# Inverse roots of all layer norms but the first as a power on GpSimd

## What was changed

A new constant tile `root` holds -0.5 and is set once at the start. In norms 1, 2 and 3, VectorE still takes `bn_aggr`, then signals GpSimd and waits. GpSimd adds epsilon, raises to the power -0.5, multiplies the mean by -1 and by the root, and signals; VectorE and ScalarE go on from there. The fourteen instructions of VectorE's `inverse_root` remain for norm 0 alone. In GpSimd's stream the blocks of norms 1 and 2 get places 10 and 42; both blocks of norm 3 stand ahead of both bias adds of L763.

```diff
+        root = sb("root", [P, NT])
...
+        ln_mean = by_norm("ln_mean", 1)
...
+            pool.memset(root[:, :], -0.5).then_inc(ev("root_set"), 1)
...
+            def inverse_root(n, h):
+
+                rows = half_tiles(h)
+                var, less_mean, r = norm[:, 0, rows], norm[:, 5, rows], norm[:, 4, rows]
+                pool.wait_ge(ln_mean[n][h].sem, ln_mean[n][h].at(1))
+                own_step("pool", pool, pool.tensor_scalar(var, mv[:, rows, 1], LN_EPS, None, ALU.add))
+                own_step("pool", pool, pool.tensor_tensor(r, var, root[:, rows], ALU.pow))
+                own_step("pool", pool, pool.tensor_scalar(less_mean, mv[:, rows, 0], -1.0, None, ALU.mult))
+                ln_ready[n][h].step(pool.tensor_tensor(less_mean, less_mean, r, ALU.mult))
+
+            pool.wait_ge(ev("root_set"), 1)
+
             def steps(h):
+                yield place(h, 10)
+                inverse_root(1, h)
                 yield place(h, 20)
...
+                yield place(h, 42)
+                inverse_root(2, h)
...
+            for h in range(NH):
+                inverse_root(3, h)
             for h in range(NH):
                 pool.wait_ge(ln_hT[3][h].sem, ln_hT[3][h].at(CT))
...
             def norm_half(n, h):
                 for i in range(h * TH, (h + 1) * TH):
                     last = V.bn_aggr(mv[:, i], bn[:, i])
-                own_(last)
-                inverse_root(ln_ready[n][h], half_tiles(h), own_)
+                ln_mean[n][h].step(last)
+                wait(ln_ready[n][h], 1)
```

## The computation

```python
def _layernorm(x, axis=-1, eps=1e-05):
    m = jnp.mean(x, axis=axis, keepdims=True)
    v = jnp.var(x, axis=axis, keepdims=True)
    return (x - m) / jnp.sqrt(v + eps)

h = _layernorm(x) * (1 + ca) + sa;  x = x + ga * attention(h)         # norm 0
h = _layernorm(x) * (1 + cb) + sb;  x = x + gb * small_mlp(h)         # norm 1
# second block, with its own sa, ca, ga, sb, cb, gb
h = _layernorm(x) * (1 + ca) + sa;  x = x + ga * state_space(h)       # norm 2
h = _layernorm(x) * (1 + cb) + sb;  x = x + gb * butterfly_mlp(h)     # norm 3
```

## Where the time went without the edit

| | |
|---|---|
| median of 3 runs | 613.31 us (611.72 to 615.01) |
| profiled execution, its own time | 614.78 us |
| span of its slowest core (core 4) | 613.0 us |
| TensorE matmul busy | 500.8 us (82%) |
| VectorE busy | 424.6 us (69%) |
| GpSimd busy | 297.2 us (48%) |
| ScalarE busy | 286.4 us (47%) |
| chain that ended last | TensorE 51%, VectorE 23%, issue 11%, GpSimd 7% |
| TensorE's granted clock, mean | 0.930 |

### One profiled run, no edit

The page is one execution under the profiler, slowest core; times in us unless marked ns, Lnnn a source line. Parts: engine busy times, 40 slices in busy tenths (PEclk is TensorE's granted clock), DMA queues, the critical chain, the costliest instruction groups (busy, mean ns, idle before and its releaser), DMA issues.

```text
span 613.0 us, 9390 instructions; the slowest of 8 cores (605.6 to 613.0 us)
## 1 busy us (share of the span) xinstructions
PE 500.8 (82%) x3736; PEld 329.7 (54%) x3736; DVE 424.6 (69%) x701; ACT 286.4 (47%) x364; POOL 297.2 (48%) x212
## 2 busy tenths in 40 slices
PE   2999798999899998997998586556665665889997
PEld 2857666555556776663443254343443434574486
DVE  4267396989896344467757999999999999363011
ACT  0323013444335768645554655566556555546300
POOL 1000313999995001001001999999999999203000
PEclk9999597999899999997999868899888888899999
DMA  8964774200000000000000221111111110000001
GB/s 213 245 212 143 219 228 133 68 4 2 3 2 3 4 2 2 2 2 0 2 1 36 68 69 36 35 56 47 35 38 65 35 35 1 0 1 1 0 23 46
DMA packets 19889, 32.45 MB, mean 53 GB/s; under 512 B 4259, under 2 KB 12963, under 8 KB 19843
## 3 DMA queue, kind: packets, MB, share of 16 engines
q1 hardware_dynamic: 18614, 30.73, 17.1%
q10 hardware_dynamic: 1232, 1.12, 0.5%
HBM read 24.25 MB, written 1.21 MB: 42 GB/s over the span
## 4 chain that ended last, share of the span: by engine, by line
PE 51%; DVE 23%; issue 11%; POOL 7%; ACT 3%; DMA 3%; SPq 2%; DVEq 0%; ACTq 0%
DVE slots L1183 6%; PE PS L1602 5%; PE PS L1558 5%; POOL arena L753 5%; PE PS L1867 5%; PE PS L1857 4%; DVE arena L1354 4%; PE PS L1571 4%; DVE arena L1342 4%; PE PS L1817 3%; PE PS L1465 3%; PE PS L1415 3%; PE PS L1842 2%; POOL arena L742 2%; DMA arena<-in_WqT 2%
## 5 line engine op out<-in xcount | busy, mean ns | idle before, releaser
L753 POOL TENSOR_TENSOR arena<-arena 128x1024 f32<-128x1024 f32 x64 | 150.6, 2384 | 49.3 <-DMA arena<-b_d 49.3
L1817 PE MATMUL PS<-ident,arena 128*128 128x128 f32 x448 | 78.0, 305 | 69.1 <-DVE arena L1342 58.9
L1354 DVE TENSOR_TENSOR_SCAN arena<-PS,arena 128x1024 f32<-128x1024 f32 x56 | 127.3, 2278 | 0.5 <-ACT PS L961 0.5
L1817 PEld LDWEIGHTS PS<-ident,arena 128*128 128x128 f32 x448 | 57.7, 157 | 106.3 <-DVE arena L1342 45.2
L1183 DVE TENSOR_REDUCE slots<-PS 128x1 f32<-128x512 f32 (+3 forms) x152 | 93.2, 659 | 22.6 <-PE PS L1561 20.8
L934 ACT ACTIVATE arena<-PS 128x1024 f32<-128x1024 f32 x72 | 73.6, 1024 | 72.8 <-PE PS L1571 56.1
L961 ACT ACTIVATE PS<-arena,a_neg 128x1024 f32<-128x1024 f32 x64 | 71.4, 1115 | 10.7 <-DVE arena L1354 9.2
L1558 PE MATMUL PS<-arena 96*128 96x512 bf16 (+3 forms) x192 | 60.8, 354 | 7.6 <-DMA arena<-arena 2.8
L1571 PE MATMUL PS<-arena 99*128 99x128 bf16 x576 | 56.2, 221 | 0.0
L1602 PE MATMUL PS<-arena 128*32 128x128 f32 x1152 | 51.5, 282 | 0.0
L1342 DVE SCALAR_TENSOR_TENSOR arena<-PS,c_t,arena 128x512 f32<-128x512 f32 x64 | 46.6, 728 | 3.7 <-PE PS L1817 3.5
(11 more groups left out here) (230 smaller groups left out, 919.0 us busy)
## 6 DMA issues: line engine op xcount, KB each, us to landing
arena<-b_d SPq DMA_DIRECT2D x16, 512.0 KB, 3.7
arena<-arena SPq DMA_DIRECT2D x22, 192.0 KB
arena<-arena SPq DMA_DIRECT2D x22, 64.0 KB
z_first<-in_x SPq DMA_DIRECT2D x2, 512.0 KB, 7.2
arena<-in_WqT SPq DMA_DIRECT2D x1, 1024.0 KB, 12.8
arena<-in_WkT SPq DMA_DIRECT2D x1, 1024.0 KB, 15.2
w_in<-in_WvT SPq DMA_DIRECT2D x1, 1024.0 KB, 16.9
X<-in_L_ffn_W_expT SPq DMA_DIRECT2D x1, 1024.0 KB, 11.0
```

The lines of the kernel that those rows point to most:

```text
L753: u_ready.step(pool.tensor_tensor(u_r[n % URING], dtx[:, d], bb[(s + 1) % 2], ALU.mult))
L1354: h_ready.step(V.tensor_tensor_scan(h_r[n % HRING], a_psum[n % 2], u_r[n % URING], 0.0, ALU.mult, ALU.add))
L1817: last = tr(PS[:, TURN_BANKS[n % len(TURN_BANKS)], d * P:(d + 1) * P], h_r[(s * DTL + d) % HRING][:, i * P:(i + 1) * P], ident[:, :])
```

## Forecast, written ahead of the run

TensorE was taken to wait for normalized tiles behind VectorE's inverse root. Gains of 1.2 + 1.2 + 1.0 = 3.4 us, less a little given back, made 613.3 - 3.1 = 610.2 us, range 606.0 to 618.0.

## Timing with the edit

Faster: a run takes 0.53% less time than it did.

| | before | after |
|---|---|---|
| median of 20 runs each | 613.96 us | 610.97 us |
| ratio of after to before | | 0.9947, 95% interval 0.9928 to 0.9967 |
| profiled execution, its own time | 614.78 us | 611.85 us |
| span of its slowest core | 613.0 us (core 4) | 610.1 us (core 0) |

The page of the kernel after says what moved in sum: VectorE is busy 414.6 us in place of 424.6 with 84 instructions fewer, GpSimd 307.3 in place of 297.2 us.

A forecast was written before the change was run, and what follows sets the result against it.

The forecast's parts named there:

- Norm 3: Norm 3's two blocks: half 0 to give the full 1.2 us; half 1, with norm 2's half 1, 1.0 us together.
- What bounds the kernel there: Norms 1 to 3: TensorE waits for turned tiles, which wait for VectorE's inverse root, 2.6 us each, six times.
- The old block: VectorE's inverse root, first to last instruction: 2.6 us, six times, always at about that length.
- The cost of the new block: Four GpSimd instructions and two handovers per block: about 1.4 us, 1.2 us shorter than before.
- The power: GpSimd's power instruction in each block: no row, taken as 0.5 us, two and a half 128x4 multiplies.
- The other three instructions: GpSimd's add and two multiplies in each block: 0.6 us, from 199 ns for a 128x4 multiply.
- the gaps and handovers: Between instructions and engines in each new block: estimated at 0.3 us in all.
- Which blocks pay: Of six blocks, two give 1.2 us each, two give 1.0 us together, the two earlier ones nothing: 3.4 us.
- The first, at 226 us: Earlier block at 226 us: TensorE has attention work in hand, so nothing was counted.
- The one at 256 us: Earlier block at 256 us: TensorE has attention work in hand, so nothing was counted.
- the moved bias add: GpSimd's bias add beside norm 3's later root: now stands behind the root, within the same 0.64 us of slack.
- The rival: A 4 us power makes each block 4.9 us, the time about 625 us; slower by over 0.5% had chance 0.22.

## Afterwards

### Why the prediction held in its time, and where its sum failed

The kernel was forecast at 610.2 us and took 610.97, a gain of 3.0 us (ratio 0.9947, interval 0.9928 to 0.9967) where 3.1 were forecast. The sum came out by terms that missed in both directions.

**The main cause** is that the short chain from a norm's statistics to its first normalized tile, here called a block, is 0.49 us shorter in four of six places, all on TensorE's path, and that with shorter blocks TensorE's clock no longer falls just ahead of the scan. Three of these blocks lie ahead of the scan and give 1.4 us (94.7 to 93.3 us between the first bias add of norm 1 and the last copy of `c_t`). The absent fall gives 1.9 us more (188.7 to 186.8 us from there to the last scan), on the six cores of eight that had it. Norm 3 gives back 0.2 us net. The sum is about 3.1 us. The other two cores, the slowest among them, had lost 1.3 to 1.4 us to a longer or a further fall elsewhere, and from norm 1 to the last product they gained 2.0 and 2.4 us, where the others gained 2.8 to 3.2. It is the length that does it and not the engine: with the root left on VectorE and one Newton step fewer (a block of 1.98 us) the kernel's ratio to before was 0.9894 (interval 0.9788 to 1.0000, which just reaches 1), and its stretch from norm 1 to the last product took 380 us, against 384 before and 381 with the change. With the root on GpSimd and two idle instructions put in (a block of 2.69 us) it took the time of before (ratio 0.9995, interval 0.9947 to 1.0043), and that stretch 386 us, 1.5 of the added 1.8 us behind the scan.

**What bounds the kernel there** was read rightly: TensorE waits for the normalized tiles that it has to turn, and they wait for the root. The old block was put at 2.6 us from its first to its last root instruction, always at about that length; it is 2.57 us from the statistics to the first normalized tile, and 3.04 us in norm 3's half 1 on seven cores of eight.

**The cost of the new block was the step that failed.** The power was put at 0.5 us, by analogy with a small multiply, for want of a row. It takes 1.04 us, five times the 0.20 us of a multiply of the same 128x4 tile. The other three instructions take 0.67 us together (0.6 was forecast) and the gaps and handovers 2.08 - 1.04 - 0.67 = 0.37 us (0.3 forecast). So the block is 2.08 us and not 1.4, and each is worth 0.49 us and not 1.2; most of the miss is the power's 0.54 us.

**Which blocks pay** was half right. The first, at 226 us, gives nothing, as forecast: the stretch behind it takes 8.9 us before and after. The one at 256 us was counted as nothing and does pay: it belongs to the three behind the 1.4 us. Behind it the next block's statistics start 49.9 us after the first norm statistics of norm 1, where they started 50.4 us after them before. TensorE had other work in hand there, but its order is fixed and its later work is held back in turn.

**Norm 3** was to give 1.2 us in half 0 and part of 1.0 us in half 1. Half 0 gave 0.5 us. For half 1 the forecast read 0.64 us of TensorE's idle time as slack to be won. Those were its weight loads'; its matmuls ran on without a gap there before, so nearly nothing was to be won. The forecast also took the moved bias add, which then stands behind the root, as touching no more than that slack. It starts 0.08 us ahead of VectorE's two normalizing instructions and stretches them from 0.73 to 2.73 us. With the bias adds held back until those had ended, the stretch from the last output product of the scan stage to the last expansion product took 28.2 us in place of 29.3, against 28.4 before. With norm 3 alone on GpSimd the kernel was not faster (ratio 0.9982, interval 0.9943 to 1.0021), and with norms 1 and 2 alone it had all of the gain (0.9922, interval 0.9880 to 0.9963).

**TensorE's clock** was not in the sum at all, and it is the largest single term. Before, six cores of eight had a granted clock of 0.59 to 0.60, nearly all at 1.2 GHz in place of 2.4, in the 8 us behind the last copy of `c_t`, and two products of the step size took 2.07 us in place of 1.12. Over all traces, kernels with blocks of 2.57 us or more ahead of the scan had that fall on 13 cores of 24, kernels with 1.98 or 2.08 us on none of 32; on one core of each group the granted clock was 0.85 or 0.86 in those 8 us, with no longer stretch, and these are not counted. The place of the first fall does not explain this: among cores whose opening was not slowed and whose clock first fell 53.4 to 54.4 us behind the start of norm 1's first statistics, the second fall came on 10 of 10 with the longer blocks and on none of 18 with the shorter. The Trainium skill, in "TensorE: Matmul & The Clock Gate", Part 1, says that the clock is set by how busy the array has been of late; the trace agrees as far as both falls follow stretches in which TensorE had waited. The waiting alone does not tell: on core 0, in the 6 us ahead of the place of this fall, TensorE was busy 0.81, 1.98 and 1.68 us in steps of 2 us before, with a fall behind them, and 0.81, 1.97 and 1.68 us with the change, with none. So that shorter blocks and the absent fall go together is shown, and by what path the one brings the other stays open: no run moved the fall and nothing else. Open too is why, of the twelve cores with the longer blocks and a slowed opening only three had it.

**The rival**, a power of 4 us and a time of 625 us, did not come to pass; with its 1.04 us the power was well under the 1.7 us at which the change would have been worth nothing by the forecast's own sum.

### What to carry to other kernels

Ahead of moving a short dependent chain to another engine, price the operation that has no row by a run of its own, since one unknown term can be the whole margin: here the power was put at 0.5 us and measured 1.04, which took away 0.54 of the 1.2 us expected of each block. Then ask whether the chain can be made shorter where it stands; one Newton step fewer on VectorE, where the accuracy allows it, shortened the block more than the move did. When work moves into an engine's ordered stream, look at what that engine now starts next, and beside which instruction of its neighbour.

### What the runs showed of the hardware

- A power of GpSimd on a 128x4 fp32 tile takes 1036 to 1042 ns, with a spread of 6 ns, and its multiply of the same tile about 200 ns. From the end of VectorE's statistics to GpSimd's first instruction there are 0.09 us, and from the end of its last one to VectorE's next 0.03 us.
- A large `tensor_tensor` of GpSimd (2.34 us) beside a `tensor_scalar` of VectorE stretched that one instruction from 0.41 to 2.41 us, about the length of the other. Before, a 128x4 `tensor_scalar` of the root that started beside such a bias add took 0.64 us in place of 0.17 and ended 0.03 us behind it, while the add of a PSUM tile, the two statistics instructions and the `bn_aggr` that VectorE ran beside the same bias add kept the 0.38 to 0.42 us that they take without it. The Trainium skill, in "GPSIMD Engine Reference", section 1, says that the two engines share their way into SBUF and contend there for VectorE's instructions in a two-port mode or with two inputs from SBUF; the trace shows contention for this pair, and no run here shows in which mode the instruction ran.
- A fall of the clock costs about the same wherever it lands in a dense stretch. TensorE's clock fell for 3 to 4 us around the turn of norm 1's half 1 in all cores of before and of after but core 4 of before, where it fell for about 7 us. On most cores of before the turn itself ran at half clock (1.9 to 2.0 us in place of 1.2), on core 3 mostly the products behind it (the turn took 1.36 us), and the stretch up to the last `c_t` copy was 94.9 us with core 3 and 94.5 to 94.8 us with the others, but 96.0 us with the longer fall. Where the fall was absent, on cores of the experiments whose opening had been slow, the same stretch was 1.6 us shorter: 91.5 in place of 93.2 us with two Newton steps, 93.2 in place of 94.8 us with norm 3 alone on GpSimd.
